# An audio tower on eight cores: where the causal mask enters the score maxima, who rounds the middle parts, and a new order of the instances

**Profile.** How to read it: one execution, slowest core, us unless ns; L and a number is a source line. 1 busy time by engine, 2 the same in 40 slices (tenths; PEclk the granted TensorE clock), 3 DMA queues, 4 the chain that set the end, 5 groups by cost and what they waited for, 6 DMA issues and landing times.

```text
span 194.5 us, 4796 instructions; the slowest of 8 cores (188.9 to 194.5 us)
## 1 busy us (share of the span) xinstructions
PE 177.0 (91%) x1552; PEld 136.2 (70%) x1552; DVE 130.4 (67%) x497; ACT 127.7 (66%) x282; POOL 79.3 (41%) x212
## 2 busy tenths in 40 slices
PE   6899987797999999999999999999999999989780
PEld 2447855574766987878798777869869977866450
DVE  7861486738845679749787696598788895254640
ACT  2305978534898887898689779947687586842020
POOL 5231788353642168256327254552233233040400
PEclk9856999669999999999999999999999999999997
DMA  5947053854867555426733843175420101000101
GB/s 89 229 108 196 14 127 83 186 152 110 206 166 184 144 149 130 129 60 150 188 106 77 207 115 89 44 190 127 115 79 5 40 3 40 2 17 26 40 7 46
DMA packets 16051, 20.29 MB, mean 104 GB/s; under 512 B 3615, under 2 KB 15703, under 8 KB 16023
## 3 DMA queue, kind: packets, MB, share of 16 engines
q1 hardware_dynamic: 15459, 19.51, 39.9%
q10 hardware_dynamic: 564, 0.43, 1.2%
HBM read 12.24 MB, written 7.68 MB: 102 GB/s over the span
## 4 chain that ended last, share of the span: by engine, by line
PE 62%; ACT 14%; DVE 11%; issue 6%; POOL 2%; DMA 2%; ACTq 1%; POOLq 0%; DVEq 0%
PE logits_ps L785 6%; PE back_ps L858 6%; PE front_ps L719 4%; PE logits_ps L787 4%; PE score_ps L739 4%; PE back_ps L896 4%; ACT queries L1086 4%; PE mix_ps L816 3%; PE mix_ps L830 3%; PE mix_ps L814 3%; DVE x L1495 2%; ACT probs L1097 2%; ACT whole L1062 2%; PE back_ps L907 2%; DMA ident<-in_identity 2%
## 5 line engine op out<-in xcount | busy, mean ns | idle before, releaser
L1097 ACT ACTIVATE probs<-logits_ps 125x375 f32<-125x375 f32 x96 | 42.0, 485 | 6.5 <-PE logits_ps L789 6.3
L1444 DVE CUSTOM_DVE_ANT_0 masked<-score_ps,later 125x125 bf16<-125x125 f32 x96 | 29.9, 348 | 3.2 <-PE score_ps L742 2.9
L1437 DVE TENSOR_REDUCE peak<-score_ps 125x3 f32<-125x375 f32 x48 | 26.0, 542 | 6.0 <-PE score_ps L751 4.6
L785 PE MATMUL logits_ps<-later_keys_t,ident_b 125*125 125x250 bf16 x96 | 27.8, 290 | 1.5 <-ACT queries L1086 0.9
L1208 POOL TENSOR_TENSOR left<-whole,parts 128x250 f32<-128x250 f32 x24 | 15.5, 648 | 29.4 <-ACT parts L1065 29.2
L1086 ACT COPY queries<-logits_ps 12x1000 bf16<-12x1000 bf16 x24 | 23.6, 985 | 5.1 <-PE logits_ps L765 3.1
L787 PE MATMUL logits_ps<-queries,keys 108*125 108x250 bf16 x96 | 26.1, 272 | 0.0
L739 PE MATMUL score_ps<-keys,queries 96*125 96x250 bf16 x96 | 25.6, 277 | 0.4 <-DVE peak L1437 0.3
L789 PE MATMUL logits_ps<-queries,keys 108*125 108x125 bf16 x96 | 20.9, 218 | 0.0
L742 PE MATMUL score_ps<-keys,queries 96*125 96x125 bf16 x96 | 20.5, 218 | 0.0
L785 PEld LDWEIGHTS logits_ps<-later_keys_t,ident_b 125*125 125x125 bf16 x96 | 12.9, 134 | 9.8 <-ACT queries L1086 5.5
(11 more groups left out here) (167 smaller groups left out, 406.7 us busy)
## 6 DMA issues: line engine op xcount, KB each, us to landing
parts_kept<-parts SPq DMA_DIRECT2D x32, 187.5 KB, 3.4
queries<-parts_kept SPq DMA_DIRECT2D x48, 93.8 KB, 2.5
keys<-parts_kept SPq DMA_DIRECT2D x24, 125.0 KB, 2.7
keys<-parts_kept SPq DMA_DIRECT2D x24, 62.5 KB, 2.6
out<-result SPq DMA_DIRECT2D x7, 168.0 KB
w_i<-in_w_t SPq DMA_DIRECT2D x2, 576.0 KB, 8.5
frames<-in_frames SPq DMA_DIRECT2D x8, 93.8 KB, 4.8
wqk<-in_wqk ACTq DMA_DIRECT2D x1, 288.0 KB, 4.4
```

Of the source, the lines that this page charges most:

```text
L785: mm(bank[:, 0:NT], ident_b[0:TB, 0:TB], later_keys_t[:], start=True, stop=False, skip_group_check=True)
L1097: nc.scalar.activation(probs[G % 2][:, j, :], logits_ps[0:TB, m % 2, 0:TRI], ACT.Exp, scale=HD ** -0.5).then_inc(exp_done, 1)
L1437: v.tensor_reduce(peak[G % 2][:, j, :], score_ps[0:TB, n % 2, 0:TRI].rearrange("p (s k) -> p s k", k=TB), AX, ALU.max).then_inc(max_ready, 1)
L1444: last = v.tensor_tensor_reduce(masked[n % 2][:, keys_of], score_ps[0:TB, n % 2, keys_of], later[:, TB - b * TB:2 * TB], 1.0, MASKED, ALU. ...
```

**Timings so far.**

| | us |
|---|---|
| median of 3 runs (lowest, highest) | 194.67 (194.37, 195.63) |
| the profiled execution's own time | 196.27 |
| its span, slowest core (core 7) | 194.5 |
| spans of the eight cores | 188.9 to 194.5 |
| TensorE busy | 177.0 (91%) |
| VectorE busy | 130.4 (67%) |
| ScalarE busy | 127.7 (66%) |
| GpSimd busy | 79.3 (41%) |

**Task.**

```python
# _L0_tok_ref: 250 frames of 100 samples per row
power = fft.real ** 2 + fft.imag ** 2
mel_energies = jnp.einsum('bnf,mf->bnm', power, mel_filters)
log_energies = jnp.log(mel_energies + 1e-06)
mfcc = jnp.einsum('bnm,km->bnk', log_energies, dct)
out = mfcc @ w_proj + b_proj
# _L0_attn_ref: 12 heads of 16, T = 250, C = 192
q = split_heads(x @ wq.T + bq)
k = split_heads(x @ wk.T + bk)
v = split_heads(x @ wv.T + bv)
logits = jnp.einsum('bhtd,bhsd->bhts', q, k) * scale
logits = jnp.where(causal[None, None], logits, jnp.finfo(logits.dtype).min)
weights = jax.nn.softmax(logits, axis=-1)
attn = jnp.einsum('bhts,bhsd->bhtd', weights, v)
attn = attn.transpose(0, 2, 1, 3).reshape(B, T, C)
return attn @ wo.T
# _L0_ffn_ref: integer matmuls around a table of 64 GELU codes
q = jnp.clip(jnp.round(hidden_states / S_FC_IN) + ZP_FC_IN, -128, 127).astype(jnp.int32)
acc1 = (q - ZP_FC_IN) @ W1.T + b1
g_in = jnp.clip(jnp.round(acc1.astype(jnp.float32) * M1) + ZP_G_IN, -128, 127).astype(jnp.int32)
g_out = gelu_lut[g_in + 128]
acc2 = (g_out - ZP_G_OUT) @ W2.T
y = acc2.astype(jnp.float32) * (S_G_OUT * W2_S) + b2
# the whole
h = tok(x); h = h + attn(layernorm(h)); h = h + ffn(layernorm(h))
```

**Patch.** VectorE adds the mask in all four heads of a group, so the product that added it in heads 0 and 2 goes. Part 1 of the queries and keys is rounded by GpSimd, between `left` and part 2. The filler products read a tile of 128 x 128, broadcast to 512 columns, that VectorE fills ahead of everything else; 8 of them stand before the first spectrum in place of 5, two more stand at each of the places 1 and 4 and five in place of four between 40 and 43, while those at 27 and 32 go. All place tuples are new; those not shown below differ in the same way.

```diff
-DVE_MASKED = (1, 3)
+DVE_MASKED = (0, 1, 2, 3)
...
-PE_SCORES = (44, 45, 50, 51, 53, 54, 55, 58, 59, 62, 64, 66, 74, 75, 78, 80, 84, 85, 88, 90, 96,
...
+PE_SCORES = (47, 48, 51, 52, 53, 55, 56, 59, 60, 63, 68, 69, 74, 75, 78, 80, 84, 85, 88, 90, 94, 95,
...
-FILL_FIRST = 5
-FILL_AT = (27, 32, 40, 41, 43, 43, 392, 397, 397, 397, 397, 397, 399, 399, 399, 399, 399, 399, 399,
-    399, 400, 400, 403, 403, 403, 403)
...
+FILL_FIRST = 8
+FILL_AT = (1, 1, 4, 4, 40, 42, 42, 43, 43, 392, 397, 397, 397, 397, 397, 399, 399, 399, 399, 399, 399,
+    399, 399, 400, 400, 403, 403, 403, 403)
...
-ACT_PART1 = (11, 14, 19, 28, 31, 34, 41, 42, 45, 49, 55, 57, 81, 88, 89, 106, 107, 117, 135, 137,
-    144, 165, 172, 178)
...
-POOL_PART2 = (5, 6, 10, 15, 17, 19, 23, 24, 27, 31, 35, 36, 41, 45, 47, 53, 54, 57, 64, 65, 68, 75,
-    77, 80)
...
+POOL_PART2 = (5, 8, 13, 19, 22, 26, 31, 34, 36, 43, 44, 47, 55, 58, 61, 67, 72, 75, 84, 87, 90, 98,
+    101, 103)
+POOL_PART1 = (4, 7, 11, 17, 20, 25, 29, 32, 35, 40, 41, 46, 53, 56, 60, 66, 70, 74, 82, 85, 88, 95,
+    99, 102)
...
@@ -240,7 +240,7 @@
         ones_b = sb("ones_b", [128, TB], BF16)
         mel_eps = sb("mel_eps", [128, 1])
         ln_eps = sb("ln_eps", [128, 1])
-        busy = sb("busy", [128, 512], BF16)
+        busy = sb("busy", [128, 128], BF16)
         per_s_in = sb("per_s_in", [128, 1])
         minus_half = sb("minus_half", [128, 1])
         mel_t = sb("mel_t", [2 * BINS, KP])
@@ -929,8 +929,9 @@
                         pe.wait_ge(base_row_ready, 1)
                 else:
                     return
+                wide = busy[:].unsqueeze(1).to_broadcast([128, 4, 128])
                 for _ in range(count):
-                    mm(into, busy[:, 0:128], busy[:], start=True, stop=True)
+                    mm(into, busy[:], wide, start=True, stop=True)
 
             pe.wait_ge(busy_ready, 1)
             fill(FILL_FIRST)
@@ -1064,13 +1065,6 @@
                 act.wait_ge(whole_ready, G + 1)
                 nc.scalar.copy(parts[r % 2][:, 0, g, :], whole[G % 2][:]).then_inc(part0_ready, 1)
 
-            def part1(r, g):
-
-                G = r * GROUPS + g
-                act.wait_ge(left_ready, G + 1)
-                nc.scalar.copy(parts[r % 2][:, 1, g, :], left[G % 2][:]).then_inc(part1_ready, 1)
-
-
             def shift_keep(G):
 
                 act.wait_ge(shift_turned, G + 1)
@@ -1137,8 +1131,6 @@
                     hid_keep(r)
                 for G in due(ACT_PART0, t):
                     part0(*divmod(G, GROUPS))
-                for G in due(ACT_PART1, t):
-                    part1(*divmod(G, GROUPS))
                 for r in due(ACT_VALUES, t):
                     val_keep(r)
                 for G in due(ACT_SHIFT, t):
@@ -1208,6 +1200,12 @@
                 v.tensor_tensor(left[G % 2][:], whole[G % 2][:], parts[r % 2][:, 0, g, :], ALU.subtract
                                 ).then_inc(left_ready, 1)
 
+            def part1(r, g):
+
+                G = r * GROUPS + g
+                pool.wait_ge(left_ready, G + 1)
+                v.tensor_copy(parts[r % 2][:, 1, g, :], left[G % 2][:]).then_inc(part1_ready, 1)
+
             def part2(r, g):
 
                 G = r * GROUPS + g
@@ -1266,6 +1264,8 @@
                     root_front(r)
                 for G in due(POOL_LEFT, t):
                     left_of(*divmod(G, GROUPS))
+                for G in due(POOL_PART1, t):
+                    part1(*divmod(G, GROUPS))
                 for G in due(POOL_PART2, t):
                     part2(*divmod(G, GROUPS))
                 for G in due(POOL_SPLIT, t):
@@ -1541,8 +1541,8 @@
                     "p (b d) -> p b d", d=D), tab[0:TB, 3:4], hid1_base[:],
                     ALU.mult, ALU.add).then_inc(result_ready, 1)
 
+            v.memset(busy[:], 1.0).then_inc(busy_ready, 1)
             v.memset(mel_t[:], 0.0).then_inc(weights_padded, 1)
-            v.memset(busy[:], 1.0).then_inc(busy_ready, 1)
             v.memset(mel_out[:], 0.0)
             v.memset(mel_qk[:], 0.0)
             v.memset(mel_v[:], 0.0).then_inc(weights_padded, 1)
```

More of the change, by code:

```diff
@@ L58 @@
 ACT_CHUNKS = (2, 3, 5)
-PE_SPECTRUM = (0, 5, 7, 10, 14, 18, 21, 28)
-PE_MEL = (2, 9, 13, 17, 25, 30, 34, 37)
-PE_EMBED = (4, 16, 20, 24, 27, 32, 39, 41)
+PE_SPECTRUM = (0, 5, 7, 10, 13, 24, 27, 30)
+PE_MEL = (3, 9, 12, 16, 19, 29, 34, 38)
+PE_EMBED = (4, 17, 20, 23, 26, 32, 37, 40)
 PE_MEL_OUT = 1
-PE_MEL_TURN = 3
+PE_MEL_TURN = 2
 PE_QKV = 6
[L67 to L71, removed]
@@ L72 @@
-PE_VALUES = (22, 23, 35, 36, 47, 48, 68, 69, 121, 124, 171, 173, 213, 214, 272, 273)
-PE_SCORES = (44, 45, 50, 51, 53, 54, 55, 58, 59, 62, 64, 66, 74, 75, 78, 80, 84, 85, 88, 90, 96,
[4 rows of a table removed]
-PE_SHIFT = (56, 70, 79, 89, 101, 117, 131, 149, 164, 180, 197, 210, 226, 238, 251, 262, 284, 296,
-    312, 323, 335, 352, 359, 368)
-PE_LOGITS = (60, 61, 65, 67, 72, 73, 76, 77, 82, 83, 86, 87, 92, 93, 97, 98, 105, 106, 109, 111,
[4 rows of a table removed]
-PE_MIX = (71, 81, 91, 118, 129, 134, 155, 176, 181, 219, 227, 232, 255, 274, 278, 303, 307, 313,
-    347, 351, 362, 374, 382, 387)
@@ L87 @@
[L87 to L91, removed]
+PE_BASE = 44
+PE_MASK = 14
+PE_TURN = (8, 25, 39, 49, 97, 140, 196, 240)
+PE_PROJECT = (11, 15, 18, 28, 31, 33, 41, 42, 43, 50, 54, 58, 103, 108, 113, 145, 149, 154, 202,
+    207, 211, 246, 251, 257)
@@ new lines @@
+PE_VALUES = (21, 22, 35, 36, 45, 46, 64, 65, 119, 120, 159, 168, 228, 229, 265, 266)
+PE_SCORES = (47, 48, 51, 52, 53, 55, 56, 59, 60, 63, 68, 69, 74, 75, 78, 80, 84, 85, 88, 90, 94, 95,
[4 rows of a table added]
+PE_SHIFT = (57, 70, 79, 89, 98, 115, 125, 143, 161, 174, 186, 197, 218, 225, 241, 270, 284, 297,
+    313, 317, 332, 344, 363, 376)
+PE_LOGITS = (61, 62, 66, 67, 72, 73, 76, 77, 82, 83, 86, 87, 92, 93, 99, 100, 105, 107, 110, 111,
[4 rows of a table added]
+PE_MIX = (71, 81, 91, 116, 130, 134, 171, 179, 190, 215, 231, 234, 267, 275, 286, 302, 315, 320,
+    341, 350, 356, 378, 382, 387)
@@ L92 @@
+PE_BACK = (96, 102, 141, 146, 195, 201, 239, 245, 291, 296, 325, 331, 360, 365, 389, 390)
+PE_TURN2 = (106, 155, 210, 256, 301, 337, 370, 392)
+PE_OUT = (123, 124, 162, 163, 216, 217, 260, 261, 303, 304, 342, 343, 374, 375, 394, 395)
+PE_CODES = (139, 184, 232, 277, 329, 369, 388, 399)
+PE_FFN1 = (144, 157, 169, 204, 209, 214, 248, 259, 262, 282, 294, 300, 335, 349, 354, 373, 377, 381,
     391, 393, 396, 400, 401, 402)
-PE_FFN2 = (165, 166, 199, 200, 266, 267, 325, 326, 357, 358, 385, 386, 397, 398, 403, 404)
+PE_FFN2 = (172, 173, 221, 222, 268, 269, 309, 312, 362, 364, 385, 386, 397, 398, 403, 404)
@@ L107 @@
[L107 to L110, removed]
[4 rows of a table removed]
[L115 to L118, removed]
@@ L119 @@
-ACT_SIGNS2 = (112, 132, 174, 200, 218, 239, 246, 248)
-ACT_END = 249
+FILL_FIRST = 8
+FILL_AT = (1, 1, 4, 4, 40, 42, 42, 43, 43, 392, 397, 397, 397, 397, 397, 399, 399, 399, 399, 399, 399,
+    399, 399, 400, 400, 403, 403, 403, 403)
+ACT_TABLES = 31
+ACT_POWER = (0, 3, 4, 6, 9, 18, 20, 23)
+ACT_LOG = (1, 5, 8, 11, 14, 22, 27, 30)
+ACT_HID = (2, 12, 15, 17, 19, 25, 29, 32)
+ACT_PART0 = (7, 10, 13, 21, 24, 26, 33, 34, 35, 37, 38, 40, 65, 68, 71, 88, 91, 94, 118, 119, 122,
+    141, 144, 146)
+ACT_VALUES = (16, 28, 36, 59, 84, 112, 135, 162)
@@ new lines @@
+ACT_SHIFT = (39, 45, 51, 57, 62, 72, 77, 87, 97, 102, 109, 115, 127, 130, 138, 152, 160, 168, 176,
+    179, 187, 193, 204, 210)
+ACT_EXP = (41, 42, 43, 44, 47, 48, 49, 50, 53, 54, 55, 56, 60, 61, 63, 64, 66, 67, 69, 70, 75, 76,
[4 rows of a table added]
+ACT_RAW = (46, 52, 58, 73, 80, 83, 99, 105, 111, 124, 131, 134, 149, 155, 161, 171, 177, 181, 190,
+    197, 201, 212, 216, 219)
+ACT_MIXED = (74, 95, 121, 145, 169, 189, 207, 220)
+ACT_SIGNS1 = (96, 120, 147, 166, 196, 211, 221, 223)
+ACT_SIGNS2 = (98, 123, 148, 170, 200, 215, 222, 224)
@@ L122 @@
+ACT_END = 225
 DVE_CENTRE = 0
-DVE_OWN = 1
+DVE_OWN = 2
 DVE_LATER = 13
-DVE_KEYS = (3, 4, 6, 7, 9, 10)
-DVE_MEL_OUT = 2
-DVE_MEL_TURNED = 5
+DVE_KEYS = (4, 5, 6, 7, 8, 10)
+DVE_MEL_OUT = 1
+DVE_MEL_TURNED = 3
 DVE_QKV = 11
-DVE_LOOKUP = (16, 20, 21, 22, 24, 25, 27, 29)
+DVE_LOOKUP = (15, 19, 21, 22, 23, 25, 28, 30)
 DVE_BASE = 31
-DVE_STATS = (8, 14, 15, 17, 19, 23, 28, 30)
-DVE_NORM = (12, 18, 26, 34, 60, 83, 106, 135)
-DVE_MAXIMA = (32, 33, 35, 36, 38, 39, 40, 41, 43, 44, 45, 46, 48, 49, 50, 51, 53, 54, 55, 56, 59,
[4 rows of a table removed]
@@ L138 @@
[L138 to L146, removed]
@@ L147 @@
-DVE_RESULT = (96, 116, 149, 185, 205, 215, 223, 228)
+DVE_STATS = (9, 14, 16, 17, 20, 24, 26, 29)
+DVE_NORM = (12, 18, 27, 32, 60, 81, 113, 137)
+DVE_MAXIMA = (33, 34, 35, 36, 38, 39, 40, 41, 43, 44, 45, 46, 48, 49, 50, 51, 53, 54, 55, 56, 58,
[4 rows of a table added]
+DVE_JOIN = (37, 42, 47, 52, 57, 65, 70, 78, 88, 93, 103, 109, 118, 124, 134, 143, 151, 159, 166,
+    175, 182, 191, 200, 209)
+DVE_DIVIDE = (59, 62, 82, 85, 112, 115, 136, 139, 165, 168, 183, 187, 203, 206, 217, 218)
+DVE_ATTN = (72, 94, 125, 147, 172, 193, 211, 220)
```

(28 more changed lines are left out.)

**Outcome.** The edit saved 4.8% of the run time.

The changed kernel took 186.0 us (median; 185.3 to 186.0 in three runs) against 195.15 us of the kernel before: a ratio of 0.952, with a 95% interval of 0.947 to 0.958. A fourth run, in which one die showed a lower clock, took 197.7 us and is left out of the ratio. The time lies under the range that was given. The profiled execution took 185.3 us, its slowest core spans 183.5 us and the eight cores 182.2 to 183.5.

What follows compares the result with a forecast made beforehand. TensorE was taken to set the pace between 60 and 160 us. From 194.7 us, 6.3 for the mask products and 1 for the opening came off and 3 for waits came back: 190.4 us, range 187.0 to 195.0.

Steps and rivals of the forecast that it cites:

- I count 1 us for: Opening, 10 to 20 us, clock 0.58: early fillers on a tile filled first lift the clock earlier, gaining 1 us.
- 48 of them 6.3 us: TensorE's stream: removing the 48 mask products, about 0.13 us each by pace, shortens the run by 6.3 us.
- TensorE sets the pace: Between 60 and 160 us TensorE is busy 98.4 of 100 us; whatever leaves its stream shortens the run if others keep up.
- 861 ns: VectorE's masked head, 415 + 282 ns and two 82 ns accumulator reads, against 542 ns unmasked: 15.3 us more for 48 heads.
- the 91% that was forecast: VectorE from 40 to 160 us: 104.7 us of work in perhaps 115, nearly as full as TensorE.
- some 3 us: Score products on TensorE wait for the nearly full VectorE, giving back some 3 us of the gain.
- The 3.3 us net: Mask's move from TensorE to VectorE: 6.3 us saved by the products' removal, less 3 us given back by waits.
- The other side: VectorE's late peaks idle TensorE beyond the 6.3 us saved, GpSimd's copies come late: 197.5 us; slower by over 1%, chance 0.10.
- the 639 that were allowed for: GpSimd's 24 roundings of part 1: up to 639 ns each, as its subtraction of the same size, 15 us in all.

**Why the prediction was right on the side and wrong on the size.**

The prediction said faster, 190.4 us, with 187.0 as the low end; it came to 186.0. The main causes of the 9.2 us gained are two, of about equal size: TensorE reaches its full clock by 5 to 7 us on every core, where seven of eight took until 18 to 24 us (with the new opening alone the kernel took 191.5 us in place of 195.6, 4.1 us), and the new places of the instances (with everything changed but the places it took 189.9 us, 3.9 us more than the changed kernel's 186.0). The mask's move to VectorE and part 1's move to GpSimd bring, in the old order, the 1.6 us between 191.5 and 189.9, and the intervals of those two overlap. The mask's move was priced too high, which made up for part of the two terms that were too small or absent; that the side came out right rests on it in part.

**"I count 1 us for" the opening.** This term was mis-sized by a factor of four, and the row was there to read. A clock of 0.58 over 10 us with TensorE busy all the time is an estimated 4.2 us lost, worked out as 10 x (1 - 0.58). What the rows of one core did not tell is that nearly every core loses it: seven of eight reached their first score product at 40.2 to 42.5 us and the eighth at 35.2 us. On core 0 the granted clock read 1.00 while a pair of products took 1.04 us up to 20 us and 0.59 us after it. With the new fillers all cores of the changed kernel are there at 35.3 to 36.5 us. With the old opening put back into it alone, it took 189.7 us. The Trainium skill (TensorE: Matmul & The Clock Gate, Part 1: The HAM clock gate) puts the loss at the start under 1% of a typical span; here it is 2.1%, 4.1 of 195.6 us, and the measurement decides.

**"48 of them 6.3 us", TensorE sets the pace.** The products do leave the stream: 38 of them in 100 us at 0.11 us each are 4.2 us, and all 48 are 5.3. The step that failed is that what leaves the stream leaves the run. But with nothing else changed the kernel took 195.1 us in place of 195.6, and put back into the changed kernel they cost 1.1 us. In the old order the waits of the weight loads between 60 and 160 us grew from 13.5 to 17.6 us, and the same 76 heads took 95.3 us in place of 95.4. The 98.4 us of busy time in 100 us were read as an engine at its limit. They were not: a product's record of 270 ns stands where the next one starts 110 ns later, so gaps of up to 0.16 us behind it look busy, and the weight loads of the same stretch already waited 13.5 us. The Trainium skill (Perfetto Trace Analysis, Identifying the Most-Contended Engine) says that the busy share of matmuls is no good measure of how near TensorE is to its limit, as they are pipelined, and points, beside the rate of arithmetic, to the busy share of the weight loads; the trace agrees: that is 81% in this stretch, against 98%.

**"861 ns" for a masked head, 15.3 us more for VectorE.** Here lengths of records that overlap were added. In the kernel before a reduction is followed by the next instruction 0.47 us after its start (VectorE's rows, core 0):

```profile
103.51 0.55 DVE L1437 TENSOR_REDUCE peak<-score_ps 125x3 f32<-125x375 f32 x1 [0.25 <-PE score_ps L751]
103.98 0.28 DVE L1444 CUSTOM_DVE_ANT_0 masked<-score_ps,later 125x125 bf16<-125x125 f32 x1
```

and in the changed kernel a masked head by the next one 0.55 us after it (core 0):

```profile
105.39 0.28 DVE L1444 CUSTOM_DVE_ANT_0 masked<-score_ps,later 125x125 bf16<-125x125 f32 x1
105.60 0.08 DVE L1444 DVE_READ_ACCUMULATOR2_ANT peak<- 125x1 f32 x1
105.60 0.41 DVE L1444 CUSTOM_DVE_ANT_0 masked<-score_ps,later 125x250 bf16<-125x250 f32 x1
105.94 0.08 DVE L1444 DVE_READ_ACCUMULATOR2_ANT peak<- 125x1 f32 x1
105.94 0.41 DVE L1506 TENSOR_SCALAR codes_t<-back_ps 96x500 bf16<-96x500 bf16 x1
```

The difference of 0.08 us in 48 heads is 3.8 us, near the 3.1 us by which VectorE's busy time rose (130.4 to 133.5). VectorE never came near the 91% that was forecast: between 40 and 160 us it is 79% busy, and in no 20 us of them over 84%.

**"some 3 us" given back by waits.** Waits for VectorE were to take back 3 of the 6.3 us. In that stretch of the old order waits took back 4.1 of 4.2 us, 1.1 of them ended by VectorE, 0.3 by ScalarE and 2.7 by nothing that the profile shows. The 3.3 us net that were forecast for the mask's move measured 0.5 us there and 1.1 us in the new order (1.4 us between cores of like clock).

**The new places had no term.** The sum put them at nothing and gave no reason; they brought 3.9 us. What can be read ahead of a run is how many heads' logits stand behind the last score in the list: twelve before, eight after. That stretch, 12.3 us long before the change, is 8.0 us after it, while the score stretch ahead of it is not longer (116.5 and 117.3 us, the second with a drop of the clock in it). With everything changed but the places it was 12.7 us, and with part 1 put back on ScalarE at unfit places, where the whole took 199.0 us or more, it was still 8.0. Which of the moved instances carry this was not tried apart, and neither was part 1's move within the new order: of the 3.9 us, what ScalarE's relief adds once the places are new is not known.

**The other side**, 197.5 us through late peaks and GpSimd's longer chain, did not come. GpSimd rounds a part in 394 ns, well under the 639 that were allowed for, and none of TensorE's waits on core 4 of the changed kernel is ended by a transfer.

**Still open:** the changed kernel's clock drops to 0.66 to 0.83 between 40 and 50 us on every core, where six of the eight cores of before kept 1.00. With the mask products put back one core escaped it and took 2.2 to 3.5 us less from first score to last logits than the seven that did not. What makes one core escape was not found. Which part of the opening brings the early rise (the eight fillers, the four behind them, or their start at 1.06 us in place of 1.56) was not tried apart, and it is not certain to come: with everything changed but the places one core of eight stayed at the low level until 20.5 us all the same, and spanned 191.7 us in an execution of 193.5.

**What to carry to other kernels.**

Price an instruction by the distance from its start to the next start, not by the length of its record: on VectorE, adding records priced this change at 15 us where 3 came. But that price is what leaves the engine's stream, not what the run gains: on TensorE about 5 us left the stream, the run gained 0.5 to 1.4, and waits took the room. Look at the lengths of the first products on every core, and not at the clock row alone, before calling an opening small: a run is as long as its slowest core, and some early fillers can be worth more than any instruction taken out of a full-looking stretch. Where places are planned anew, compare how much of the last pass stands behind the end of the first, since here each head that stood there took about 1.0 us of the run.

**What the runs showed of the hardware that was not expected.**

- Within one execution of one program, cores differ in when TensorE leaves its 1.2 GHz level: with five opening fillers one core had its first scores at 35.7 us and the others at 38.0 to 40.2 us, and the spans of core 2 and core 3 were 182.4 and 187.0 us. Core 0 of before stayed at the low level from 10 to 20 us while TensorE was busy throughout; with eight fillers in a row and two more at two places between the first products all eight cores of the changed kernel were at the full level by 7 us, but in another kernel with the same opening one core stayed low until 20.5 us, and with the opening alone two cores fell back between 14 and 17 us.
- The granted clock of a stretch can read 1.00 while every product takes the time of the 1.2 GHz level (core 0 of before, up to 20 us).
- Taking products out of TensorE's stream brought a drop of the clock between 40 and 50 us to all cores (0.72 to 0.89), which only two of the eight had before. With the mask products back in the changed kernel, cores with such a drop took 2.2 to 3.5 us longer from first score to last logits than the one without.
- GpSimd's rounding of 128x250 elements to bf16 took 394 ns by its records, against 660 ns for its subtraction of the same size.
